# Separate key and query projections and a re-ordered slot schedule in an attention + expert kernel

## What was changed

Keys and queries have weights of their own and are projected in slots of their own, with six matmuls 256 wide each. The order is: keys of batch 0, two keys of the next batch, then the queries of a batch in pairs with a key of the next batch after each pair. The fold of the query weights moves from ahead of the loop to slot 6. Steps behind a pair of queries stand fewer slots apart: transposes of tokens 8 slots behind the pair's slot and not 9, scores 9 and not 11, ranks 11 and not 13; contexts follow their query's slot by 4. The first expert tile moves from slot 72 to 63, and the loop has 130 slots and not 150. The copied queries keep 4 buffers and not 11, the split tokens 11 and not 4.

```diff
-def front_slot(t):
-    return 2 * t
+def order():
+    batches = [range(BATCH * b, BATCH * b + BATCH) for b in range(NT // BATCH)]
+    fronts = [("k", t) for t in batches[0]]
+    for b, batch in enumerate(batches):
+        after = [("k", t) for t in batches[b + 1]] if b + 1 < len(batches) else [None] * 6
+        fronts += after[:2]
+        after = after[2:]
+        for t in batch:
+            fronts.append(("q", t))
+            if t % 2:
+                fronts += after[:1]
+                after = after[1:]
+        fronts += after
+    return fronts
+
+
+SLOT_ORDER = order()
+KEY_SLOT = [SLOT_ORDER.index(("k", t)) for t in range(NT)]
+QUERY_SLOT = [SLOT_ORDER.index(("q", t)) for t in range(NT)]
+FRONTS = [front for front in SLOT_ORDER if front]
+FRONT_AT = {SLOT_ORDER.index(front): (i,) + front for i, front in enumerate(FRONTS)}
+
+
+def front(kind, t):
+    return FRONTS.index((kind, t))
+
+
+def front_bank(i):
+    return i % 2 if i < front("q", NT - BATCH) else 1
+
+
+def key_slot(t):
+    return KEY_SLOT[t]
+
+
+def query_slot(t):
+    return QUERY_SLOT[t]
 
 
 def pair_slot(p):
-    return 4 * p + 20
-
-
-def ctx_slot(t):
-    return pair_slot(t // 2) + (1 if t % 2 == 0 else 3)
+    return query_slot(2 * p + 1) + 1
 
 
 def kv_slot(b):
-    return front_slot(BATCH * b + BATCH - 1) + 5
+    return key_slot(BATCH * b + BATCH - 1) + 5
...
-EARLY_SLOT = 72
-PACED = 12
-SLOTS = 150
+SLOTS = 130
 
 
 def c_slot(n):
-    return EARLY_SLOT + 2 * n if n < PACED else EARLY_SLOT + 2 * PACED + n - PACED
+    return 3 * n + 63 if n < 3 else n + 68
...
-    XT_RING, X_RING, E_RING, ET_RING, Y_RING, XS_RING = 4, 16, 4, 11, 8, 8
+    XT_RING, X_RING, E_RING, Y_RING, XS_RING = 11, 16, 4, 8, 8
...
-        wkq = sb("wkq", [P, 2, 2, 2, E], F32R)
+        wkc = sb("wkc", [P, 2, 2, E], F32R)
+        wqc = sb("wqc", [P, 2, 2, E], F32R)
...
-        neg_s = sb("neg_s", [P, 3, 2, E])
-        neg_max = sb("neg_max", [P, 3, 2])
+        neg_s = sb("neg_s", [P, 3, E])
+        neg_max = sb("neg_max", [P, 3])
...
-        proj_ps = [bank[i][:, :].rearrange("p (k e) -> p k e", k=2) for i in range(2)]
+        proj_ps = [bank[i][:, 0:E] for i in range(2)]
...
-            def maximum(t, i):
-                dve.wait_ge(proj_ready, projected(t) + (1 if i and not t else 0))
-                if t >= 3:
-                    dve.wait_ge(exp_ready, 2 * (t - 3) + 2)
-                dve.tensor_tensor_reduce(neg_s[:, t % 3, i, :], proj_ps[t % 2][:, i, :], (bk_row, bq_row)[i][:, :],
-                                         -1.0, 3.0e38, ALU.add, ALU.min,
-                                         neg_max[:, t % 3, i:i + 1]).then_inc(neg_ready, 1)
+            def maximum(i, kind, t):
+                dve.wait_ge(proj_ready, i + 1)
+                if i >= 3:
+                    dve.wait_ge(exp_ready, i - 2)
+                row = bk_row if kind == "k" else bq_row
+                dve.tensor_tensor_reduce(neg_s[:, i % 3, :], proj_ps[front_bank(i)], row[:, :], -1.0, 3.0e38,
+                                         ALU.add, ALU.min, neg_max[:, i % 3:i % 3 + 1]).then_inc(neg_ready, 1)
...
             split(0)
             save_fold(0, bk_row)
+            split(1)
+            split(2)
             dve.wait_ge(fold_saved, 2)
-            maximum(0, 0)
-            widen(1, wq_loaded)
-            split(1)
-            save_fold(1, bq_row)
-            dve.wait_ge(fold_saved, 4)
 
             routing, table, word = iter(()), iter(()), None
             for S in range(SLOTS):
+                for g in groups.get(S - 10, ()):
+                    routing = route(g)
                 for g in groups.get(S - 12, ()):
-                    routing = route(g)
-                for g in groups.get(S - 14, ()):
                     routing = place(g)
-                if S - 16 in cut_at:
-                    table = tables(cut_at[S - 16])
-
-                for t in fronts.get(S - 1, ()):
+                if S - 14 in cut_at:
+                    table = tables(cut_at[S - 14])
+
+                for t in keys.get(S - 1, ()):
                     key_scale(t)
                 for b in kvs.get(S - 1, ()):
                     key_values(b)
                 for p in pairs.get(S - 4, ()):
                     denominators(p)
                 next(routing, None)
+                for t in splits.get(S, ()):
+                    if t >= 3:
+                        split(t)
                 for p in pairs.get(S - 4, ()):
                     divide(p)
                 next(routing, None)
                 next(table, None)
                 for p in pairs.get(S - 5, ()):
+                    statistics(2 * p)
+                    statistics(2 * p + 1)
+                next(routing, None)
+                if S in FRONT_AT:
+                    maximum(*FRONT_AT[S])
+                next(table, None)
+                for p in pairs.get(S - 4, ()):
                     add_tokens(p)
                 next(routing, None)
-                for p in pairs.get(S - 7, ()):
+                for p in pairs.get(S - 5, ()):
+                    moments(p)
+                for p in pairs.get(S - 6, ()):
                     shifts(p)
-                for p in pairs.get(S - 6, ()):
-                    statistics(2 * p)
-                    statistics(2 * p + 1)
                 next(table, None)
                 next(routing, None)
-                for t in fronts.get(S, ()):
-                    if t:
-                        maximum(t, 0)
-                    maximum(t, 1)
-                next(routing, None)
-                for p in pairs.get(S - 6, ()):
-                    moments(p)
-                for t in splits.get(S, ()):
-                    if t >= 2:
-                        split(t)
-                next(table, None)
 
                 if S == 1:
                     signs()
+                if S == 2:
                     tables_start()
-                if S - 16 == group_slot(CUT_GROUP[-1]):
+                if S == 4:
+                    widen(1, wq_loaded)
+                if S == 6:
+                    save_fold(1, bq_row)
+                    dve.wait_ge(fold_saved, 4)
+                if S - 14 == group_slot(CUT_GROUP[-1]):
                     for _ in table:
                         pass
 
...
-            def project(t, part):
-
-                pe.wait_ge(xTs_ready, t + 1)
-                if t >= 2:
-                    pe.wait_ge(neg_ready, 2 * (t - 2) + 2)
+            def project(i, kind, t):
+                weights = wkc if kind == "k" else wqc
+                if kind == "k":
+                    pe.wait_ge(xTs_ready, t + 1)
+                elif t == 0:
+                    pe.wait_ge(fold_saved, 4)
+                earlier = [j for j in range(i) if front_bank(j) == front_bank(i)]
+                if earlier:
+                    pe.wait_ge(neg_ready, earlier[-1] + 1)
 
 
                 for xi, wi in ((0, 0), (0, 1), (1, 0)):
                     for c in range(2):
-                        last = pe.matmul(proj_ps[t % 2][:, part, :], xTs[:, t % XT_RING, xi, c, :],
-                                         wkq[:, wi, c, part, :], start=(xi + wi + c == 0), stop=((xi, c) == (1, 1)))
+                        last = pe.matmul(proj_ps[front_bank(i)], xTs[:, t % XT_RING, xi, c, :], weights[:, wi, c, :],
+                                         start=(xi + wi + c == 0), stop=((xi, c) == (1, 1)))
                 last.then_inc(proj_ready, 1)
...
             pe.wait_ge(fold_saved, 1)
-            project(0, 0)
-            pe.wait_ge(fold_saved, 2)
-            fold(1, wq_loaded)
-            pe.wait_ge(fold_saved, 4)
-            pe.wait_ge(neg_ready, 1)
-            project(0, 1)
             pe.wait_ge(consts_v, 7)
             word = None
             for S in range(SLOTS):
-                for t in fronts.get(S, ()):
-                    if t:
-                        project(t, slice(0, 2))
+                if S == 6:
+                    fold(1, wq_loaded)
+                if S in FRONT_AT:
+                    project(*FRONT_AT[S])
                 for t in gs.get(S, ()):
                     key_products(t)
-                for t in fronts.get(S - 3, ()):
+                for t in queries.get(S - 2, ()):
                     query_transposes(t)
-                for t in ctxs.get(S, ()):
+                for t in queries.get(S - 4, ()):
                     contexts(t)
+                for p in pairs.get(S - 8, ()):
+                    token_transposes(p)
                 for p in pairs.get(S - 9, ()):
-                    token_transposes(p)
-                for p in pairs.get(S - 11, ()):
                     scores(p)
                 for b in kvs.get(S, ()):
                     key_values(b)
-                for g in groups.get(S - 13, ()):
+                for g in groups.get(S - 11, ()):
                     ranks(g)
-                if S - 15 in cut_at:
-                    counts(cut_at[S - 15])
+                if S - 13 in cut_at:
```

(57 more changed lines are left out.)

11 lines of the change are left out of this document (5 added, 6 removed).

## The program it belongs to

```python
q = softmax((x @ Wq.T + bq) @ Wfq.T + bfq)
k = softmax((x @ Wk.T + bk) @ Wfk.T + bfk)
v = x @ Wv.T + bv
# 16 heads of 16 columns each
scores = einsum('bhsd,bhtd->bhst', q, k)
ctx = einsum('bhst,bhtd->bhsd', scores / sum(scores, -1), v)
x1 = layernorm(x + ctx)
expert = argmax(x1 @ sign(tile_sigs).T)          # one of 8 for each token
out = layernorm(x1 + x1 @ W[expert] + b[expert])
```

## The kernel as it stood

| what | value |
|---|---|
| time, median of 3 runs | 234.51 us (234.27 to 239.74) |
| time of the profiled execution | 233.59 us |
| span of the profiled execution | 231.9 us |
| TensorE matmul busy | 190.1 us (82%) |
| TensorE weight load busy (overlaps) | 157.4 us (68%) |
| VectorE busy | 151.9 us (66%) |
| ScalarE busy | 127.5 us (55%) |
| GpSimd busy | 99.9 us (43%) |

### Its profile

The page is one execution under the profiler, slowest core; times in us unless marked ns, Lnnn a source line. Parts: engine busy times, 40 slices in busy tenths (PEclk is TensorE's granted clock), DMA queues, the critical chain, the costliest instruction groups (busy, mean ns, idle before and its releaser), DMA issues.

```text
span 231.9 us, 4528 instructions
## 1 busy us (share of the span) xinstructions
PE 190.1 (82%) x1068; PEld 157.4 (68%) x1068; DVE 151.9 (66%) x647; ACT 127.5 (55%) x353; POOL 99.9 (43%) x133
## 2 busy tenths in 40 slices
PE   6789888999999899999999959997875969994000
PEld 2667666788889688889888858975654758883000
DVE  0274455468877978977979788599879447877000
ACT  2014655656778377685768634546652648788300
POOL 6001212121225422476562705162677746777770
PEclk9999999999999999999999995899999799999555
DMA  4960503940072050251420126121748667741210
GB/s 116 368 198 0 181 4 124 318 160 35 0 275 89 3 181 1 78 201 70 138 71 1 68 83 179 47 74 36 226 136 271 217 170 220 242 144 58 99 41 0
DMA packets 21225, 28.56 MB, mean 123 GB/s; under 512 B 3117, under 2 KB 16942, under 8 KB 21072
## 3 DMA queue, kind: packets, MB, share of 16 engines
q1 hardware_dynamic: 17168, 19.34, 26.3%
q0 software_dynamic: 3456, 8.66, 10.2%
q10 hardware_dynamic: 576, 0.26, 0.7%
HBM read 18.52 MB, written 10.65 MB: 126 GB/s over the span
## 4 chain that ended last, share of the span: by engine, by line
PE 52%; DVE 21%; issue 8%; SPq 5%; POOL 4%; DMA 4%; ACT 3%; DVEq 1%; POOLq 1%; ACTq 0%
PE bank L990 20%; PE bank L1006 8%; PE pair_banks L1040 5%; PE bank L1117 4%; POOL out L504 4%; PE bank L1065 4%; DMA w_raw<-in_WfkT 3%; PE bank L967 2%; DVE neg_s L679 2%; DVE xTs L672 2%; PE bank L1030 2%; PE pair_banks L1117 2%; PE bank L1050 2%; DVE yc L868 2%; DVE ctxn L717 2%
## 5 line engine op out<-in xcount | busy, mean ns | idle before, releaser
L990 PE MATMUL bank<-wkq,xTs 128*128 128x512 f32 (+1 forms) x198 | 52.9, 403 | 4.6 <-DVE xTs L672 3.3
L504 POOL DMA_INDIRECT out<-o_sb,xs_id x39 | 37.9, 972 | 20.7 <-ACT o_sb L599 12.1
L990 PEld LDWEIGHTS bank<-wkq,xTs 128*128 128x128 f32 x198 | 34.3, 190 | 13.9 <-DVE xTs L672 6.4
L567 ACT ACTIVATE ek<-neg_s,neg_max 128x256 f32<-128x256 f32 x32 | 16.3, 509 | 46.3 <-DVE neg_max L679 46.3
L488 POOL TENSOR_TENSOR esum<-esum,ekn 128x256 f32<-128x256 f32 x24 | 17.7, 737 | 55.7 <-ACT ekn L539 55.7
L495 POOL DMA_INDIRECT routed_rows<-x,row_of x32 | 32.7, 1022 | 20.6 <-DVE row_of L779 12.5
L1117 PE MATMUL bank<-w_sb,xsT 128*128 x128 | 35.7, 404 | 4.9 <-DVE yc L868 2.8
L1006 PE MATMUL bank<-ekn,x_sb 128*128 128x256 f32 x128 | 32.5, 380 | 0.3 <-ACT ekn L539 0.3
L1117 PEld LDWEIGHTS bank<-w_sb,xsT 128*128 128x128 f32 x128 | 23.2, 202 | 9.2 <-issue 7.1
L679 DVE CUSTOM_DVE_ANT_0 neg_s<-bank,bk_row 128x256 f32<-128x256 f32 x32 | 13.6, 424 | 24.1 <-PE bank L990 23.8
L1006 PEld LDWEIGHTS bank<-ekn,x_sb 128*128 128x128 f32 x128 | 24.0, 188 | 4.9 <-issue 0.7
(11 more groups left out here) (124 smaller groups left out, 319.4 us busy)
## 6 DMA issues: line engine op xcount, KB each, us to landing
xs<-routed_rows SPq DMA_DIRECT2D x39, 132.0 KB, 2.8
xT_sb<-in_xT SPq DMA_DIRECT2D x8, 512.0 KB, 4.8
x_sb<-in_x SPq DMA_DIRECT2D x8, 512.0 KB, 4.0
w_sb<-in_W SPq DMA_DIRECT2D x2, 1024.0 KB, 10.4
routed_rows<-filler SPq DMA_DIRECT2D x8, 132.0 KB
bias_sb<-in_b SPq DMA_DIRECT2D x1, 1024.0 KB, 6.3
out<-o_sb,xs_id POOLq DMA_INDIRECT x39, 2.6
routed_rows<-x,row_of POOLq DMA_INDIRECT x32, 2.5
```

The costliest lines, as they stand in the source:

```text
L504: pool.indirect_dma_start(out=out, out_offset=bass.IndirectOffsetOnAxis(ap=xs_id[:, n:n + 1], axis=0), in_=o_sb[:, n % Y_RING, :], in_offs ...
L990: last = pe.matmul(proj_ps[t % 2][:, part, :], xTs[:, t % XT_RING, xi, c, :], wkq[:, wi, c, part, :], start=(xi + wi + c == 0), stop=((xi, ...
```

## Forecast, written ahead of the run

Attention was taken as bound by TensorE and the end as set by routing. Narrow projections cost 13 us, idle time, clock and start give back 10.5, so +2.5 us: 237 us, range 227 to 245.

## Measured

Slower: a run takes 2.6% more time than it did.

The changed kernel took 241.14 us (median of 4 runs, 240.35 to 242.73), the kernel before 237.05 us beside it (median of 4, 234.27 to 239.74). The ratio is 1.0265, with a 95% interval of 1.0164 to 1.0365: slower, while the interval leaves open whether by more than 2%. Runs of one kernel scatter (the kernel before took 232.2 to 242.5 us over all its runs here), and the ratios leave out runs over 1.5% above the fastest of their kernel, so they differ from the quotient of the medians.

What follows compares the result with a forecast made beforehand.

Steps and rivals of the forecast that it cites:

- gains of 10.5 us: Idle and low-clock time coming back: 6 us idle and 3 us low clock behind attention, 1.5 us at the start.
- 13 us for narrow matmuls: Key and query projections as 256-wide matmuls: 0.36 to 0.52 us more for each of 31 tiles, 11 to 16 us.
- 6 us of TensorE's idle time: Behind the last projections: steps closer together and spread over more of the projections give back 6 us of idle time.
- 3 us of low clock behind attention: Behind the last projections, clock 0.89 from 120 to 150 us: closer, more spread steps give back 3 us.
- The change does nothing to the time after the first load of the last phase: Last 19 expert tiles, first load at 186.13 us: the 45.8 us left of the 231.9 us span stay unchanged.
- The 1.5 us that the forecast gave to the start: At the start, the second key no longer waits for the query fold and query projection at 17.35 us: 1.5 us gained.

## Review

### Why the prediction was right in its range, and wrong in its terms

The forecast was 237 us, within 227 to 245; the kernel took 241.14 us beside 237.05 us. The direction (slower) and the range held. The size did not: the forecast is 2.5 us above the 234.51 us it was counted from, the medians are 4.1 us apart, and the ratio of 1.0265 stands for 6.2 us. Nor did the sum behind it: a cost of 13 us that isn't there, gains of 10.5 us of which 2 to 5 showed at the last ranks, and two losses, of about 5 and 4 us, that it had no term for. That these came out inside the range is luck.

**The main cause.** GpSimd adds the identity to the expert weights in two operations of 2.35 and 2.38 us. In the new order both meet VectorE operations that stand still until they end: a subtraction of 3.31 us that otherwise takes 0.42, and a cast of 2.35 us that otherwise takes 0.28. TensorE waits 1.29 and 1.19 us for VectorE after that, and its granted clock falls to 0.50 for about 10 us. Together that made the step between two batches' key and value products 6.7 us longer (40.3 and 33.6 us with and without the additions; 40.0 and 40.4 us in two more traces of the new order with them, 33.6 in one more without). With the additions cut into sixteen pieces, and everything still computed, the changed kernel took 235.27 us. The kernel before pays for the same meeting, but less: its first addition ran beside VectorE operations that were not held up, and only the second caught one pair. In its trace, VectorE and then GpSimd:

```profile
71.39 0.75 DVE L731 BATCH_NORM_STATS2 stats<-y 128x6 f32<-128x256 f32 x2
72.61 0.42 DVE L679 CUSTOM_DVE_ANT_0 neg_s<-bank,bk_row 128x256 f32<-128x256 f32 x1 [0.47 <-PE bank L990]
...
76.14 2.13 DVE L703 TENSOR_SCALAR kvd<-head_mask,ksum 128x8 f32<-128x8 f32 x2
```

```profile
71.00 2.60 POOL L473 TENSOR_TENSOR w_sb<-w_sb,ident 128x1024 f32<-128x1024 f32 x1 [2.04 <-DMA bias_sb<-in_b]
...
75.73 2.38 POOL L473 TENSOR_TENSOR w_sb<-w_sb,ident 128x1024 f32<-128x1024 f32 x1
```

The operation at 72.61 us reads TensorE's bank, the two statistics at 71.39 us read one tile each in the on-chip memory SBUF, and they take their usual 0.42 and 0.75 us in the middle of GpSimd's addition; the pair of multiplications at 76.14 us, on tiles in SBUF, takes 2.13 us. This is one trace, of an execution of 233.59 us: in a kernel of the old order whose projections alone were split, both additions held VectorE for 2.8 us and the step took 35.2 us, so the old order can meet them worse than here.

With the additions left out of both kernels they took 234.62 us (changed) and 235.17 us (before) on one chip. So without the additions the change is neutral, as far as six runs of each can tell, and its loss is this meeting. With the additions in pieces in both kernels that isn't shown: their medians are level (235.27 and 234.92 us), but on two chips, and the ratios to the kernel before on each (1.0011 and 0.987) differ by 1.4%.

**The term that failed: 13 us for narrow matmuls.** The prediction took 2.01 us for the two halves of a tile from two groups of six at 12.76 and 17.35 us. Those stand in the first microseconds, where each group starts after a wait and its whole length counts. In the busy stretch of the changed kernel six are as long (0.96 us from 54.82 us on), but begin before the matmuls ahead of them have ended, and in the chain they take 0.71 to 0.82 us, so two halves cost 1.4 to 1.6 us, what the joint projection took. The kernel before with only its projections split took 239.25 us beside 237.94 us (ratio 1.0126, 0.997 to 1.028): 1.3 us by the medians, 3 by the ratio, at most 6.5 by its interval, and not 11 to 16. From the first batch's key and value product to the second's it is 28.9 us in that kernel (47.26 to 76.15) where it was 28.6 (45.36 to 73.91), so 0.04 us a tile.

**Idle time came back in one place and was added in another.** The forecast gave 6 us of TensorE's idle time and 3 us of low clock behind attention. The clock there is 1.00 from 120 to 150 us where it was 0.89, and from the last projection to the last ranks 21.3 us go by (153.13 to 174.46) and not 45.4 (126.50 to 171.88). But the steps ahead have idle time that they hadn't. The first step between two batches' key and value products, before and after (columns as in the busy times by stretch):

```profile
45.36:73.91 28.55, 28.35 (x167) 24.36 (x165) 22.41 (x91) 19.00 (x54) 7.77 (x8) 1.00 0.35 127
```

```profile
35.88:67.25 31.37, 30.22 (x227) 28.35 (x226) 23.94 (x96) 21.47 (x59) 5.22 (x7) 1.00 0.29 102
```

TensorE stands still 0.2 us of the first and 1.2 us of the second. With the additions left out of both kernels, it stands still 0.5 us in the three such steps together before and 4.4 us after, and 7.1 and 3.7 us from the last of these products to the last ranks: the idle time has moved, and what came back is the clock (0.87 and 1.00 in that last stretch). The last ranks come 1.9 us earlier in this pair (167.62 and 169.49 us), and 4.9 us earlier with the additions in pieces in both (166.24 and 171.14). The 1.5 us that the forecast gave to the start were taken apart by no run.

**"The change does nothing to the time after the first load of the last phase" held within 1.3 us; the path from the last ranks to that load had no term.** From the first load of the last phase to the end it is 47.1 us (45.8 before). But from the last ranks to that load it is 18.6 us, where it was 14.2. That eats the gain: with the pieces in both kernels the load comes at 185.61 us (changed) and 185.54 us (before), in spite of the 4.9 us at the ranks. The rows of GpSimd in the changed kernel show a part of it:

```profile
168.11 0.97 POOL L523 DMA_INDIRECT routed_rows<-x,row_of  x1 [0.30 <-issue]
172.37 0.97 POOL L532 DMA_INDIRECT out<-o_sb,xs_id  x1 [3.29 <-ACT o_sb L627]
173.64 0.97 POOL L523 DMA_INDIRECT routed_rows<-x,row_of  x1 [0.30 <-issue]
```

An output scatter whose tile isn't ready holds the queue for 3.29 us, and row scatters that are needed for routing stand behind it. Between the last ranks and the last count there are now 3.4 us, and 1.4 before. The last matmuls of each, in the changed kernel and in the kernel before:

```profile
174.46 0.18 PE L1114 MATMUL bank<-onehot,ones 128*128 128x32 f16 x1
...
177.81 0.17 PE L1121 MATMUL bank<-onehot,ones 128*128 128x8 f16 x1
```

```profile
171.88 0.18 PE L1082 MATMUL bank<-onehot,ones 128*128 128x32 f16 x1
173.27 0.17 PE L1089 MATMUL bank<-onehot,ones 128*128 128x8 f16 x1
```

The products of two expert tiles stand between them on TensorE now; with the expert tiles from the ninth on moved back by eight slots, the count followed the ranks by 1.5 us. Then come eight pad stores on SyncE:

```profile
181.52 8.94 SPq L444 DMA_DIRECT2D routed_rows<-filler  x8
193.04 19.63 SPq L457 DMA_DIRECT2D xs<-routed_rows  x19
```

These 8.9 us were 8.5 before; ahead of them 3.7 us go by from the count and not 2.4, and behind them 2.6 us and not 1.9, with 1.7 us of waiting for a row scatter. With the additions left out, the row scatters put first and the expert tiles from the thirteenth on moved back by four slots, the changed kernel took 231.97 us and not 234.62. That a tail as short as before's 14.2 us would be worth the whole 4 us was not shown: the shortest of a changed kernel here was 16.2 (with the row scatters put first alone, 239.27 us). Moving the expert tiles from the ninth on behind the routing made it slower (243.31 us): the loads ahead of the pad stores then wait for the tiles' buffers, 13.2 us in all where it was 6.7.

**The sum again, by the two traces.** The span grew by 8.2 us: 2.6 to the last ranks, 4.3 from there to the first load of the last phase, 1.3 after it. In the 2.6 us there are 5.2 of the meeting (6.7 less 1.5) and a gain of 2.6 us that covers all the rest, the start included. These are two executions; the medians are 4.1 us apart. The start of this trace seems slow by chance: the clock was 0.50 from 7.5 to 10 us, and the first key and value product came at 35.88 us, where eight of nine experiments with the same start had it at 32.7 to 34.6 (the ninth 35.74).

What stays open: how often the old order meets the additions badly, which may be a part of the scatter of its runs, and whether a third bank for the projections would remove the waits for the maximum (7.1 us in all in the changed kernel, 2.5 of them behind the meeting); neither was tried.

### What to carry to other kernels

Take the duration of a matmul from the stretch in which it will run, not from the first one in the trace: six of the same width took 1.0 us at the start and 0.71 us in a row of others, whose ends they overlap. A new order of slots also moves what runs beside what; look for long GpSimd operations on tiles, and ask which VectorE operations they will now meet, since an engine that stands still still counts as busy. When a step is brought forward, follow it through every in-order queue to the step that really opens the next stage.

### What was not expected of the hardware

A GpSimd addition of 128x1024 elements (2.35 and 2.38 us) stops some VectorE operations until it ends: 0.42 became 3.31 us, 0.28 became 2.35 us, while reads of TensorE's bank beside it kept their 0.42 us. The Trainium skill, page "SBUF — State Buffer", section "Who interferes with whom", says that VectorE's second port pair is shared with GpSimd as an exclusive lock, which operations with two inputs in that memory and copies or casts can need. The trace agrees in both kinds of operation (the subtraction with two inputs, the cast with one) and in the one that isn't held up. By the recorded starts the subtraction began 0.7 us ahead of GpSimd's addition (84.94 and 85.60 us) and still took until its end; starts on GpSimd are rough, so which of the two came first isn't shown.

Cutting the operation into sixteen didn't make it harmless: where pieces ran back to back, a VectorE operation of 0.41 us took 1.80 us.
